# A two-layer decoder with routed experts: tiles of the expert stage are loaded quarter by quarter, in the order in which their rows become complete, and results go through a ring of six buffers

## The chip, the cores and the metric

The kernel runs on one core of a Trainium2 chip. The metric is the device time of one execution in microseconds; the median of three runs of the kernel before is 1233.73 us (1232.64 to 1234.37). Engines are named as in the profile: PE (TensorE) for matmuls, DVE (VectorE), ACT (ScalarE), POOL (GpSimd) and SP (SyncE, which here only issues DMAs).

## What is computed

The reference is a decoder with two layers on x of 32 batches x 128 tokens x 128 channels. Each layer is a mixer, a cross attention and a feed-forward part, each on a normalised x and added to it. The change lies in the feed-forward part of layer 0, a mixture of 8 experts in which each token goes to its two best:

```python
logits = xf @ router_w.T                          # 4096 tokens, 8 experts
probs = softmax(logits); topk_probs, topk_idx = top_k(probs, 2)
topk_probs = topk_probs / sum(topk_probs)
combine = zeros((N, E)).at[arange(N)[:, None], topk_idx].add(topk_probs)
h = gelu_new(einsum('nc,ech->neh', xf, w_fc) + b_fc)      # 128 -> 512
out = einsum('neh,ehc->nec', h, w_proj) + b_proj          # 512 -> 128
y = einsum('nec,ne->nc', out, combine)
```

## The kernel before

The program is a chain of blocks with a barrier between them: load, time mix, attention 0, experts, state space, attention 1, ffn. The function `experts` is the block around the change. Names: B = 32 batches, T = 128 tokens, E = 8 experts, `RQ` = 4 quarters of `RB` = 8 batches, `CH` = 4, `W` = `TILE` = 512 rows, `NT` = 23 tiles.

The block has three parts.

1. Routing. By quarters of batches, DVE normalises, PE computes router scores (`route`), DVE finds each token's two experts (`top_two`), PE counts how many rows each expert has so far (`count`), and DVE turns that into slots (`find_slots`). Slots of one expert are consecutive: an expert's first 512 rows, in order of batches, are its first tile, and so on. When a quarter has its slots, POOL scatters its normalised rows from `h_rows` to the DRAM buffer `sorted_h` by indirect DMA: 8 batches x 2 choices = 16 DMAs of 128 rows a quarter, 64 in all. After the last quarter `find_tiles` computes for each of the 23 tile numbers the expert (`expert_of`) and the 512-row spot in `sorted_h` (`spot_of`), expert by expert. 23 is the most that can be needed; the numbers left over process an unused spot.
2. While POOL still scatters, PE and ACT compute keys and values of the context for layer 1 (`context`, unrelated to the experts).
3. The tiles. SP loads for tile n the expert's first weights (`load_fc`), its second weights (`load_proj`) and its 512 rows (`load_rows`), each into one of two buffers. PE turns the rows (`turn`, L1696), does 12 matmuls of the hidden layer (`hidden`), 12 of the output (`output`) and turns the result back (`turn_back`, L1721). ACT and DVE split operands into high and low halves; DVE scales the result into `y_rows` (`rows`, L1528), and POOL scatters it to `sorted_y` with 4 indirect DMAs (L1398). The engines' programs are software pipelines made by `skewed`, in which a stage with lag k works on tile n + k in slot n: on PE the order in a slot is turn(n+2), hidden(n+1), output(n), turn_back(n-1), on DVE it ends in rows(n-2). The middle of each pipeline is a hardware loop over pairs of tiles.

Each engine runs its own instructions in program order, so a wait holds all that is behind it on that engine. The waits that the change touches are these:

```python
if n == 0: sp.wait_ge(scattered, B * 2 * 16)      # load_rows: all 64 scatters have landed
dve.wait_ge(stored[p], it * CH * 16)              # rows: result n - 2 has landed (two buffers)
pool.wait_ge(dy.sem, dy.done(it, f"r{p}"))        # before the 4 result DMAs of tile n
```

After the tiles SP waits until all results have landed and loads them back in 8 DMAs (L1384), DVE adds them to x (`join`, L1565), and the block ends.

Of the kernel before, what the change touches and what calls it, by code (L numbers as in the profile page):

```python
# [15 lines left out]
CH = 4  # L16
# [320 lines left out]
def skewed(eng, turns, items, *stages, count=None):  # L337
# [37 lines left out]
    late = min(late, turns - early)  # L375
# [471 lines left out]
def attention_block(nc, mem, ctx, layer, v_mask_in, tokens, split):  # L847
# [13 lines left out]

    causal = layer == 0
# [34 lines left out]
    masks = sem("masks")  # L897
    setup = sem("setup") if causal else None
    cleared, padded = sem("cleared"), sem("padded")
    bias_pe, bias_dve = sem("bias_pe"), sem("bias_dve")  # L900
    weights_made = None if causal else sem("ffn_weights")
    rows_loaded = [sem("v_rows0"), sem("v_rows1")]
# [4 lines left out]
    k_split = sem("k_split")  # L907
# [26 lines left out]
    with nc.Block() as block:  # L934
        @block.sync
        def _(sp):
# [5 lines left out]
            sp.wait_ge(cleared, 1)  # L942
# [5 lines left out]
            sp.wait_ge(masks, 16)  # L948
            for p in range(2):
                sp.wait_ge(rows_loaded[p], NIT * ROWS_IN)  # L950

        @block.gpsimd
        def _(pool):
# [5 lines left out]
            pool.wait_ge(masks, 16)  # L959
            pool.memset(prob[:, :, 4 * GS:SPAN], 0.0).then_inc(padded, 1)  # L960
            pool.wait_ge(bias_dve, 2)
# [6 lines left out]
            pool.wait_ge(k_split, 2)  # L968

            def masked(it, n):  # L970
# [7 lines left out]
                pool.wait_ge(rows_loaded[p], it * ROWS_IN + ROWS_IN)  # L978
# [19 lines left out]
        def _(dve):  # L998
# [7 lines left out]
            if causal:  # L1006
                dve.wait_ge(bias_pe, 1)
# [3 lines left out]
            dve.wait_ge(bias_pe, 2)  # L1011
# [4 lines left out]
            dve.wait_ge(k_split, 1)  # L1016
# [27 lines left out]
        def _(act):  # L1044
# [26 lines left out]
            act.wait_ge(k_split, 2)  # L1071
# [38 lines left out]
        def _(pe):  # L1110
# [17 lines left out]
            pe.wait_ge(bias_dve, 1)  # L1128
            pe.matmul(bank(6)[:, C:2 * C], mem.ones[0:1, :], bias_row[0:1, :], start=True, stop=True).then_inc(bias_pe, 1)
            pe.wait_ge(bias_dve, 2)  # L1130
# [9 lines left out]
            pe.wait_ge(padded, 1)  # L1140
            pe.wait_ge(masks, 16)
# [62 lines left out]
MOE_CONST = [("tri", T), ("place", B), ("expert_base", E), ("keep", E * (RB + 1)), ("steps", SPOTS_OF_ONE), ("tile_no", NT), ("unused", NT * CH)]  # L1204
# [9 lines left out]
def experts(nc, mem, ctx, ctx_in, tokens, w_moe, moe_const, sorted_h, sorted_y):  # L1214
# [26 lines left out]
    hid = h_rows.rearrange("p b c -> p (b c)")[:, 0:2 * 4 * W].rearrange("p (q k w) -> p q k w", q=2, k=4)  # L1241
# [4 lines left out]
    y_rows = mem.take(2, CH, C)  # L1246
# [5 lines left out]
    spot_of = mem.take(NT).bitcast(mybir.dt.int32)  # L1252
    code_of = mem.take(NT)
# [7 lines left out]
    routing = mem.xl[:, :, :].rearrange("p b c -> p (b c)")  # L1261
    used = [0]
# [19 lines left out]
    over = temp(E, SPOTS_OF_ONE)  # L1282
    tiles, tiles_end = temp(E), temp(E)
    passed, passed_tiles = temp(NT, E), temp(NT, E)
    owner, before, spot = temp(NT), temp(NT), temp(NT)
# [3 lines left out]
    norm = Norm(nc, mem, ctx, "moen", mem.x)  # L1289
    context = Context(nc, mem, ctx, 1, tokens, *kv_views(mem.kv1[:, :]), 6)  # L1290
    const_loaded = sem("const_loaded")
# [3 lines left out]
    ds = Steps(sem("slots"), "place total share1 share2 more all picked1 picked2 where slots")  # L1295
    dn = Steps(sem("tiles"), "over tiles end passed owner moved before first spot spots experts codes")
    scattered = sem("scattered")
# [40 lines left out]
    with nc.Block() as block:  # L1338
        @block.sync
        def _(sp):  # L1340
# [11 lines left out]
            def load_rows(n):  # L1352
                it, p = turn_of(n)
                if n == 0:
                    sp.wait_ge(scattered, B * 2 * 16)
# [3 lines left out]
                spots = sorted_h.rearrange("(s p j) c -> s p (j c)", p=128, j=CH)  # L1359
                sp.dma_start(raw_h[:, p].rearrange("p j c -> p (j c)"), spots[bass.ds(at, 1)].rearrange("a p w -> p (a w)")).then_inc(h_loaded[p], 16)  # L1360
# [19 lines left out]
            for p in range(2):  # L1380
                sp.wait_ge(stored[p], (NT + 1 - p) // 2 * CH * 16)
# [18 lines left out]

        @block.vector
        def _(dve):
# [40 lines left out]
            def find_slots(q):  # L1443
# [12 lines left out]
                dve.wait_ge(er.sem, er.done(0, f"ranks{q}"))  # L1456
                dve.tensor_tensor(slot_all[q], ranks(q)[:, :, 0:RB].rearrange("p e b -> p b e"),
# [9 lines left out]
            def find_tiles():  # L1467
# [3 lines left out]
                counts = ranks(RQ - 1)[:, :, RB:RB + 1].broadcast_to([128, E, SPOTS_OF_ONE])  # L1471
                dve.tensor_tensor(over, counts, part["steps"].unsqueeze(1).broadcast_to([128, E, SPOTS_OF_ONE]), ALU.is_gt).then_inc(dn.sem, 1)
                after("over")
                dve.tensor_reduce(tiles, over, AX.X, ALU.add).then_inc(dn.sem, 1)
                after("tiles")
                dve.tensor_tensor_scan(tiles_end, mem.ones[:, 0:E], tiles, 0.0, ALU.mult, ALU.add).then_inc(dn.sem, 1)
                after("end")
                dve.tensor_tensor(passed, tiles_end.unsqueeze(1).broadcast_to([128, NT, E]),
# [905 lines left out]
```

## Time and profile before

| what | value |
|---|---|
| median of 3 runs | 1233.73 us |
| the profiled execution: its own time | 1233.32 us |
| its span (first to last instruction) | 1231.5 us |
| busy: PE, DVE, ACT, POOL | 71%, 69%, 59%, 33% |
| granted TensorE clock, mean | 0.834 |
| from POOL's first scatter to its last (start) | 434.4 to 514.2 us |
| tiles on PE, first turn to last turn back | 520.3 to 676.9 us |
| result DMAs of POOL | 544.3 to 689.3 us |

The busy shares are means over stages with different limits. The change can be read only in the stretch from 411 us (end of attention 0) to 711 us (start of the state space block). Times in rows are from the start of the span; for each row of a timeline they are start, duration, engine, line, operation, output <- input, count, and in brackets the time that the engine sat idle before it with what ended that.

### The profile page before, as it was taken

The numbers are of one execution on the slowest core, as the hardware profiler recorded it, in microseconds if no ns is written. First come the engines' busy times: TensorE is split into PE (matmuls) and PEld (weight loads), VectorE is DVE, ScalarE is ACT, GpSimd is POOL, SyncE is SP. The second block draws the span as 40 slices with busy tenths as digits, with TensorE's granted clock in tenths as the row PEclk, the third lists the DMA queues.
The fourth block names the chain that finished last, engine by engine and source line by source line (L and its number), as shares of the span: only waits on it lengthen the run. The fifth ranks groups of instructions, "written<-read, shape, count | busy, mean of one in ns | idle before, by whom it ended". The sixth has DMA issues, their size and how long they took to land. (4 is left out here: it accounts for less than half of the span.)

```text
span 1231.5 us, 24331 instructions
## 1 busy us (share of the span) xinstructions
PE 871.4 (71%) x7376; PEld 608.6 (49%) x7376; DVE 852.5 (69%) x1668; ACT 730.6 (59%) x1257; POOL 408.8 (33%) x456
## 2 busy tenths in 40 slices
PE   2873997589999772099999066678579998394007
PEld 1442676366666662078887033346256776142007
DVE  4999775256666570089998478877877776666994
ACT  3974643567777422088887058734468887277774
POOL 0000002346655167528888200000566665000000
PEclk9985898889999757599999579559879999597558
DMA  8900001101110013245552400000101010000002
GB/s 316 385 30 0 1 0 38 52 23 38 28 37 6 18 62 94 78 132 162 165 162 91 158 1 1 0 0 1 48 22 44 22 42 3 0 0 1 0 0 68
DMA packets 60303, 71.64 MB, mean 58 GB/s; under 512 B 6081, under 2 KB 39297, under 8 KB 60098
## 3 DMA queue, kind: packets, MB, share of 16 engines
q1 hardware_dynamic: 55088, 59.96, 15.9%
q0 software_dynamic: 4992, 10.36, 2.4%
q8 instruction: 39, 0.64, 0.2%
q10 hardware_dynamic: 146, 0.36, 0.1%
q14 instruction: 38, 0.31, 0.1%
HBM read 30.55 MB, written 30.02 MB: 49 GB/s over the span
## 5 line engine op out<-in xcount | busy, mean ns | idle before, releaser
L1024 DVE TENSOR_REDUCE attention<-psum 128x16 f32<-128x1232 f32 x64 | 92.3, 1442 | 101.0 <-PE psum L1155 100.9
L1398 POOL DMA_INDIRECT sorted_y<-experts x92 | 117.2, 1274 | 56.9 <-DVE experts L1528 29.1
L1104 ACT ACTIVATE attention<-psum 128x512 f32<-128x512 f32 x192 | 111.0, 595 | 36.6 <-PE psum L1162 36.1
L1162 PE MATMUL psum<-pack,attention 128*128 128x128 f32 x768 | 113.8, 285 | 6.6 <-ACT attention L1104 1.6
L958 POOL MEMSET attention<- 128x3072 f32 x2 | 5.3, 2660 | 338.6 <-POOLq L480 186.9
L1178 PE MATMUL psum<-attention 128*32 128x128 f32 x3072 | 112.3, 279 | 6.5
L1085 ACT ACTIVATE attention<-attention 128x1232 f32<-128x1232 f32 x64 | 78.9, 1232 | 45.1 <-DVE attention L1027 45.0
L1162 PEld LDWEIGHTS psum<-pack,attention 128*128 128x128 f32 x768 | 83.9, 143 | 30.5 <-issue 16.4
L1027 DVE TENSOR_TENSOR attention<-psum,attention 128x1232 f32<-128x1232 f32 x64 | 92.2, 1441 | 2.9
L1178 PEld LDWEIGHTS psum<-attention 128*32 128x32 f32 x3072 | 74.3, 109 | 38.4 <-ACT attention L1104 24.4
L980 POOL TENSOR_TENSOR attention<-attention 128x384 f32<-128x384 f32 x64 | 64.9, 1014 | 38.2 <-PE psum L1178 38.2
L1688 PE MATMUL psum<-experts_split 128*128 128x512 f32 x184 | 75.2, 409 | 1.0 <-DVE experts_split L1551 0.4
L1392 POOL DMA_INDIRECT sorted_h<-experts x64 | 61.6, 962 | 39.2 <-DVE experts L1465 20.0
L1690 PE MATMUL psum<-experts_split 128*128 128x512 f32 x184 | 72.7, 395 | 0.0
L1689 PE MATMUL psum<-experts_split 128*128 128x512 f32 x184 | 72.5, 394 | 0.0
L2089 PE MATMUL psum<-pack,ffn 128*1 128x128 f32 x5 | 1.8, 352 | 87.5 <-DVE ffn L2074 87.5
L993 POOL TENSOR_TENSOR x_res<-x_res,x_norm 128x128 f32<-128x128 f32 (+1 forms) x64 | 29.3, 458 | 91.7 <-ACT x_norm L1097 91.7
L1633 ACT ACTIVATE experts<-psum,experts 128x512 f32<-128x512 f32 x92 | 56.3, 700 | 2.3 <-PE psum L1690 2.3
L1155 PE MATMUL psum<-scores_split 32*128 32x308 f32 x768 | 46.3, 344 | 12.0 <-POOL scores_split L976 6.5
L239 ACT ACTIVATE rs<-rs 128x32 f32<-128x32 f32 x10 | 2.3, 229 | 81.6 <-DVE rs L208 71.9
L1696 PE MATMUL psum<-pack,experts 128*128 128x128 f32 x92 | 14.8, 286 | 49.0 <-DMA experts<-sorted_h 49.0
L2265 PE MATMUL psum<-ffn 128*128 128x512 f32 x96 | 45.5, 625 | 0.8 <-ACT ffn L2192 0.8
(321 smaller groups left out, 2299.3 us busy)
## 6 DMA issues: line engine op xcount, KB each, us to landing
sorted_h<-time_mix SPq DMA_DIRECT2D x65, 264.0 KB, 3.9
experts<-sorted_h SPq DMA_DIRECT2D x23, 264.0 KB, 3.2
experts<-in_w_moe SPq DMA_DIRECT2D x23, 260.0 KB, 2.7
experts<-in_w_moe SPq DMA_DIRECT2D x23, 256.0 KB, 3.0
attention<-attention SPq DMA_DIRECT2D x16, 154.0 KB
attention<-kv SPq DMA_DIRECT2D x16, 154.0 KB
pack<-in_pack SPq DMA_DIRECT2D x1, 2364.5 KB, 13.3
x_norm<-sorted_y SPq DMA_DIRECT2D x4, 512.0 KB, 5.4
```

What stands on the lines that cost most here:

```text
L980: pool.tensor_tensor(vm[:, n % 2], v_rows[:, p, b], v_mask, ALU.mult).then_inc(g.sem, 1)
L1024: dve.tensor_reduce(by_group(mx[:, n % 2].unsqueeze(2))[:, :, :, 0], scores, AX.X, ALU.max).then_inc(d.sem, 1)
L1027: dve.tensor_tensor(by_group(shifted[:, n % 2]), scores, by_group(mx[:, n % 2].unsqueeze(2).broadcast_to([128, H, S])), ALU.subtract).then ...
L1085: act.activation(prob[:, n % 2, 0:4 * GS], shifted[:, n % 2].rearrange("p h s -> p (h s)"), ACT.Exp, scale=ATT_SCALE).then_inc(a.sem, 1)
L1104: act.activation(pT[:, k], bank(4 + (NK * n + k) % 2), ACT.Copy).then_inc(af.sem, 1)
L1162: last = pe.transpose(bank(4 + (NK * n + k) % 2)[:, grp * T:(grp + 1) * T], prob[:, n % 2, grp * GS + 128 * k:grp * GS + 128 * k + 128], m ...
L1178: last = pe.matmul(bank(6 + n % 2)[rows, at:at + T], lhs[:, k, rows], pT[:, k, grp * T:(grp + 1) * T], start=(k == 0), stop=(k == NK - 1))
L1392: pool.indirect_dma_start(sorted_h, bass.IndirectOffsetOnAxis(slots[:, k, b:b + 1], 0), h_rows[:, b, :], None).then_inc(scattered, 16)
L1398: pool.indirect_dma_start(sorted_y, bass.IndirectOffsetOnAxis(dest[:, n, j:j + 1], 0), y_rows[:, p, j, :], None).then_inc(stored[p], 16)
L1688: pe.matmul(out, w_hi, x_lo, start=start, stop=False)
L1689: pe.matmul(out, w_lo, x_hi, start=False, stop=False)
L1690: return pe.matmul(out, w_hi, x_hi, start=False, stop=stop)
```

## The change

Five edits belong together.

- `find_tiles` now also computes from the counts of every quarter (`totals`, kept by a copy in `find_slots`) how many quarters a tile needs, numbers the tiles by that need instead of by expert, and gives a third table, `need_of`. It has 33 steps instead of 12.
- `scattered` becomes one semaphore a quarter. POOL waits for the quarter before, after the sixth scatter of the next, and counts `filled` up. `load_rows(n)` waits for `filled` >= need of tile n, where before the first load waited for all.
- `y_rows` has `YB` = 6 buffers instead of 2. POOL waits after the DMAs of tile n for those of tile n - 1 and counts `gone` up; `rows` waits for that.
- Because the ring's index is n % 6, DVE's tile pipeline is written out in full (`unrolled=True`) instead of looping. PE's and ACT's stay loops.
- `hid` moves from the memory of `h_rows` (which is now still being read when tiles run) to that of the routing tables; the context's buffers share memory with the ring. The constants grow by 64 words, and the attention blocks of both layers share some semaphores (their waits count on from layer 0).

```diff
@@ skewed
-    late = min(late, turns - early)
+    late = turns - early if unrolled else min(late, turns - early)
@@ experts
-    y_rows = mem.take(2, CH, C)
+    y_rows = mem.take(YB, CH, C)
...
             def load_rows(n):
                 it, p = turn_of(n)
-                if n == 0:
-                    sp.wait_ge(scattered, B * 2 * 16)
+                quarters = sp.value_load(need_of[0:1, n:n + 1], min_val=1, max_val=RQ)
                 sp.wait_ge(eh.sem, eh.done(it - 1, f"t{p}"))
                 sp.wait_ge(dq.sem, dq.done(it - 1, f"weight{p}"))
                 at = sp.value_load(spot_of[0:1, n:n + 1], min_val=0, max_val=SPOTS - 1)
                 spots = sorted_h.rearrange("(s p j) c -> s p (j c)", p=128, j=CH)
+                sp.wait_ge(filled, quarters)
...
-            for p in range(2):
-                sp.wait_ge(stored[p], (NT + 1 - p) // 2 * CH * 16)
+            sp.wait_ge(gone, YB + NT)
...
         def _(pool):
+            pool.sem_inc(gone, YB)
+            rows_of_quarter = RB * 2 * 16
             for q in range(RQ):
                 pool.wait_ge(ds.sem, ds.done(q, "slots"))
-                for b in range(q * RB, (q + 1) * RB):
+                for i in range(RB):
+                    b = q * RB + i
                     for k in range(2):
                         pool.indirect_dma_start(sorted_h, bass.IndirectOffsetOnAxis(slots[:, k, b:b + 1], 0), h_rows[:, b, :],
-                                                None).then_inc(scattered, 16)
+                                                None).then_inc(scattered[q], 16)
+                    if q and i == 2:
+                        pool.wait_ge(scattered[q - 1], rows_of_quarter)
+                        pool.sem_inc(filled, 1)
+            pool.wait_ge(scattered[RQ - 1], rows_of_quarter)
+            pool.sem_inc(filled, 1)
+
+            def landed(n):
+                it, p = turn_of(n)
+                pool.wait_ge(stored[p], (it + 1) * CH * 16)
+                pool.sem_inc(gone, 1)
+
             for n in range(NT):
                 it, p = turn_of(n)
                 pool.wait_ge(dy.sem, dy.done(it, f"r{p}"))
                 for j in range(CH):
-                    pool.indirect_dma_start(sorted_y, bass.IndirectOffsetOnAxis(dest[:, n, j:j + 1], 0), y_rows[:, p, j, :],
+                    pool.indirect_dma_start(sorted_y, bass.IndirectOffsetOnAxis(dest[:, n, j:j + 1], 0), y_rows[:, n % YB, j, :],
                                             None).then_inc(stored[p], 16)
+                if n:
+                    landed(n - 1)
+            landed(NT - 1)
...
+                dve.tensor_tensor(owned, by_tile(number), part["tile_no"].unsqueeze(2).broadcast_to([128, NT, SPOTS_OF_ONE * E]),
+                                  ALU.is_equal).then_inc(dn.sem, 1)
+                after("owned")
+                dve.tensor_tensor(owned, owned, by_tile(table), ALU.mult).then_inc(dn.sem, 1)
+                after("chosen")
+                dve.tensor_reduce(found, owned, AX.X, ALU.add).then_inc(dn.sem, 1)
...
             def rows(it, p, final=False):
                 dve.wait_ge(eb.sem, eb.done(it, f"b{p}"))
-                dve.wait_ge(stored[p], it * CH * 16)
+                n = it * 2 + p
+                dve.wait_ge(gone, n + 1)
...
-            skewed(dve, TURNS, 2, (1, bias), (0, low), (-2, rows), (1, proj_low), (2, fc_low), (2, places), (2, rows_low), count=NT)
+            skewed(dve, TURNS, 2, (1, bias), (0, low), (-2, rows), (1, proj_low), (2, fc_low), (2, places), (2, rows_low), count=NT, unrolled=True)
```

On POOL, where the third quarter's scatters and the first results stand (`moe_slots` are DVE's slots, `moe_out_dve` DVE's `rows`, `x5` means five alike), the program before has

```order
L1392 DMA sorted_h<-experts 33280x132 [waits moe_slots]
L1392 DMA sorted_h<-experts 33280x132 x15
L1398 DMA sorted_y<-experts 19968x128 [waits moe_out_dve]
L1398 DMA sorted_y<-experts 19968x128 x3
L1398 DMA sorted_y<-experts 19968x128 [waits moe_out_dve]
L1398 DMA sorted_y<-experts 19968x128 x3
```

and the changed one

```order
L1409 DMA sorted_h<-experts 33280x132 [waits moe_slots]
L1409 DMA sorted_h<-experts 33280x132 x5
L1409 DMA sorted_h<-experts 33280x132 [waits moe_scattered2]
L1409 DMA sorted_h<-experts 33280x132 x9
L1426 DMA sorted_y<-experts 19968x128 [waits moe_scattered3,moe_out_dve]
L1426 DMA sorted_y<-experts 19968x128 x3
L1426 DMA sorted_y<-experts 19968x128 [waits moe_out_dve]
L1426 DMA sorted_y<-experts 19968x128 x3
L1426 DMA sorted_y<-experts 19968x128 [waits moe_stored0,moe_out_dve]
L1426 DMA sorted_y<-experts 19968x128 x3
```

No DMA of POOL moved against another: the 64 scatters still stand ahead of the 92 result DMAs. What came in are waits, the one after the last scatter (`moe_scattered3`) and one a tile for the landing of an earlier tile.

On DVE, in the middle of the tiles, before (the end of the loop's body; ISA and REGISTER_ALU are the loop's register work):

```order
L1528 ISA
L1528 TENSOR_TENSOR experts<-psum,experts 128x512
L1546 TENSOR_TENSOR experts_split<-experts,experts_split 128x512
L1554 REGISTER_ALU
L1555 TENSOR_TENSOR experts_split<-experts,experts_split 128x512
L1536 ISA
L1536 SCALAR_TENSOR_TENSOR experts<-experts 128x4
L1537 REGISTER_ALU
L1538 ISA x2
L1538 TENSOR_TENSOR experts<-experts 128x4
```

and the same place in the changed program:

```order
L1599 TENSOR_TENSOR experts<-psum,experts 128x512
L1617 TENSOR_TENSOR experts_split<-experts,experts_split 128x512
L1626 TENSOR_TENSOR experts_split<-experts,experts_split 128x512
L1607 SCALAR_TENSOR_TENSOR experts<-experts 128x4
L1609 TENSOR_TENSOR experts<-experts 128x4
```

The order of the work is the same; the register instructions between are gone. Ahead of the tiles, `find_tiles` on DVE in the changed program has two operations and a reduction over 23 x 64 = 1472 elements:

```order
L1536 SCALAR_TENSOR_TENSOR x_norm<-x_norm,experts 128x64
L1538 TENSOR_TENSOR experts<-x_norm,experts 128x1472
L1541 TENSOR_TENSOR experts<-experts,x_norm 128x1472
L1543 TENSOR_REDUCE x_norm<-experts 128x23
L1545 TENSOR_SCALAR x_norm<-x_norm 128x23
```

In their place the program before had, from the same point, operations of at most 184 elements.

## Rows read from the trace of the kernel before

**Rows 1.** The page: costliest groups: busy, mean ns, idle before, releaser.
```profile
L1398 POOL DMA_INDIRECT sorted_y<-experts x92 | 117.2, 1274 | 56.9 <-DVE experts L1528 29.1
L1392 POOL DMA_INDIRECT sorted_h<-experts x64 | 61.6, 962 | 39.2 <-DVE experts L1465 20.0
```
**Rows 2.** Timeline of POOL: scatters and result DMAs, the first and last of each.
```profile
434.40 1.14 POOL L1392 DMA_INDIRECT sorted_h<-experts  x1 [19.98 <-DVE experts L1465]
435.85 0.95 POOL L1392 DMA_INDIRECT sorted_h<-experts  x1 [0.30 <-issue]
...
514.24 0.96 POOL L1392 DMA_INDIRECT sorted_h<-experts  x1 [0.30 <-issue]
544.33 1.15 POOL L1398 DMA_INDIRECT sorted_y<-experts  x1 [29.13 <-DVE experts L1528]
...
551.03 0.96 POOL L1398 DMA_INDIRECT sorted_y<-experts  x1 [0.30 <-issue]
...
688.30 0.96 POOL L1398 DMA_INDIRECT sorted_y<-experts  x1 [0.30 <-issue]
```
**Rows 3.** Timeline of SP: loads of rows of tiles 0, 5 and 8, results back.
```profile
517.31 1.50 SPq L1360 DMA_DIRECT2D experts<-sorted_h  x2
541.55 0.33 SPq L1360 DMA_DIRECT2D experts<-sorted_h  x1
560.97 0.33 SPq L1360 DMA_DIRECT2D experts<-sorted_h  x1
690.55 2.04 SPq L1384 DMA_DIRECT2D x_norm<-sorted_y  x4
```
**Rows 4.** Timeline of all engines, 592 to 597 us: one steady tile.
```profile
592.61 1.23 DVE L1517 TENSOR_TENSOR experts_split<-experts,experts_split 128x1024 fp32r<-128x1024 f32 x1
592.78 1.90 POOL L1398 DMA_INDIRECT sorted_y<-experts  x1 [0.30 <-issue]
593.75 0.69 DVE L1519 CAST experts_split<-experts 128x1024 fp32r<-128x1024 f32 x1
594.47 1.23 DVE L1521 TENSOR_TENSOR experts_split<-experts,experts_split 128x1024 fp32r<-128x1024 f32 x1
594.98 1.56 POOL L1398 DMA_INDIRECT sorted_y<-experts  x1 [0.30 <-issue]
596.84 0.96 POOL L1398 DMA_INDIRECT sorted_y<-experts  x1 [0.30 <-issue]
```
**Rows 5.** A stretch of steady tiles: length, busy us of PE, PEld, DVE, ACT, POOL; clock, DMA share, GB/s.
```profile
580.00:600.00 20.00, 20.00 (x99) 16.41 (x98) 19.02 (x37) 16.91 (x29) 16.34 (x13) 1.00 0.54 166
```
**Rows 6.** Timeline of DVE: `find_tiles`, the first operation of a tile, the last result.
```profile
454.42 0.34 DVE L1481 TENSOR_REDUCE x_norm<-x_norm 128x23 f32<-128x184 f32 x1
456.17 0.20 DVE L1493 TENSOR_SCALAR experts<-experts 128x23 f32<-128x23 int32 x1
474.34 0.69 DVE L1555 TENSOR_TENSOR experts_split<-experts,experts_split 128x512 fp32r<-128x512 f32 x1 [17.98 <-ACT experts_split L1626]
680.51 0.69 DVE L1528 TENSOR_TENSOR experts<-psum,experts 128x512 f32<-128x512 f32 x1 [4.36 <-DMA sorted_y<-experts]
```
**Rows 7.** PE's turns (L1696): the first, and two of consecutive steady tiles.
```profile
520.27 1.09 PE L1696 MATMUL psum<-pack,experts 128*128 128x128 f32 x4 [48.72 <-DMA experts<-sorted_h]
547.30 0.60 PE L1696 MATMUL psum<-pack,experts 128*128 128x128 f32 x4
553.67 0.60 PE L1696 MATMUL psum<-pack,experts 128*128 128x128 f32 x4
```
**Rows 8.** DMA to landing (min/median/max) of L1392, L1360, L1398, in this order.
```profile
DMA to landing us min/median/max: 2.3/2.3/3.9
DMA to landing us min/median/max: 2.9/3.2/3.3
DMA to landing us min/median/max: 2.2/2.8/4.4
```

More of the change, by code:

```diff
@@ L1252, in experts @@
     spot_of = mem.take(NT).bitcast(mybir.dt.int32)
+    need_of = mem.take(NT).bitcast(mybir.dt.int32)
     code_of = mem.take(NT)
@@ L1281, in experts @@
     gap, odds, total, share1 = ([temp(RB) for q in range(RQ)] for i in range(4))
[L1282 to L1285, printed above, removed]
+    totals = temp(RQ, E)
+    over, target, missing, table, number = (temp(SPOTS_OF_ONE, E) for i in range(5))
+    which, order = (temp(RQ, SPOTS_OF_ONE * E) for i in range(2))
+    less = temp(RQ - 1, SPOTS_OF_ONE, E)
+    found, down, need, spot, empty, owner = (temp(NT) for i in range(6))
     halves = (routing, h_rows.rearrange("p b c -> p (b c)"))
@@ L1294, in experts @@
     dt = Steps(sem("top_two"), "max1 is1 rank1 first1 one1 cand max2 gap is2 rank2 first2 one2 chosen carry passing")
-    ds = Steps(sem("slots"), "place total share1 share2 more all picked1 picked2 where slots")
-    dn = Steps(sem("tiles"), "over tiles end passed owner moved before first spot spots experts codes")
-    scattered = sem("scattered")
+    ds = Steps(sem("slots"), "place total share1 share2 more totals all picked1 picked2 where slots")
+    dn = Steps(sem("tiles"), "over target less0 less1 less2 some missing is1 is2 is3 is4 which order ordered number placed owned chosen found "
+               "down need spot empty moved spots needs eighth owner last experts codes")
+    scattered = [sem(f"scattered{q}") for q in range(RQ)]
+    filled, gone = sem("filled"), sem("gone")
     h_loaded, f_loaded, p_loaded = ([sem(f"{n}_loaded{p}") for p in range(2)] for n in "hfp")
@@ L1469, in after @@
                     dve.wait_ge(dn.sem, dn.done(0, name))
[L1471 to L1476, printed above, removed]
@@ new lines, in find_tiles @@
+                steps = part["steps"].unsqueeze(2).broadcast_to([128, SPOTS_OF_ONE, E])
+                counts = by_spot(totals[:, RQ - 1])
+                dve.wait_ge(ds.sem, ds.done(RQ - 1, "totals"))
+                dve.tensor_tensor(over, counts, steps, ALU.is_gt).then_inc(dn.sem, 1)
+                dve.scalar_tensor_tensor(target, steps, float(TILE), counts, ALU.add, ALU.min).then_inc(dn.sem, 1)
+                after("target")
+                for q in range(RQ - 1):
+                    dve.tensor_tensor(less[:, q], target, by_spot(totals[:, q]), ALU.is_gt).then_inc(dn.sem, 1)
@@ new lines, in find_tiles @@
+                after("less1")
+                dve.scalar_tensor_tensor(missing, less[:, 0], 1.0, less[:, 1], ALU.add, ALU.add).then_inc(dn.sem, 1)
+                after("some")
+                dve.tensor_tensor(missing, missing, less[:, 2], ALU.add).then_inc(dn.sem, 1)
+                after("missing")
+                for q in range(RQ):
+                    dve.tensor_scalar(which[:, q], flat(missing), float(q + 1), None, ALU.is_equal).then_inc(dn.sem, 1)
+                after(f"is{RQ}")
@@ new lines, in find_tiles @@
+                after("need")
+                dve.scalar_tensor_tensor(spot, need, -128.0, found, ALU.mult, ALU.add).then_inc(dn.sem, 1)
+                dve.tensor_scalar(empty, found, 0.0, float(SPOTS - 1), ALU.is_equal, ALU.mult).then_inc(dn.sem, 1)
+                after("empty")
+                dve.tensor_tensor(spot, spot, empty, ALU.add).then_inc(dn.sem, 1)
+                after("moved")
+                dve.tensor_copy(spot_of, spot).then_inc(dn.sem, 1)
+                dve.tensor_scalar(need_of, need, 1.0, None, ALU.max).then_inc(dn.sem, 1)
```

105 lines of the change are left out of this document (64 added, 41 removed).

## The prediction

> **What bounds the stage now.** I read the costliest groups first, then POOL's timeline, then SP's, then one steady tile on all engines.
>
> The groups show that POOL issues 64 scatters of rows at a mean of 962 ns and 92 scatters of results at 1274 ns [rows 1]. In the timeline the 64 are an unbroken chain: from the second (435.85) to the last (514.24) there are 62 steps, 1.264 us each, 0.30 of it between two instructions [rows 2]. The last ends at 515.20; SP loads the first rows at 517.31, after they have landed [rows 3, 8]. PE turns its first tile at 520.27 after 48.72 us without work [rows 7], and POOL, idle for 29.13 us, begins the results at 544.33 [rows 2].
>
> From there the timeline shows that every one of the 91 further result DMAs starts 0.30 us after the one before: POOL never waits again until 689.26 [rows 2]. So the end of the stage is set by POOL's own queue. Undisturbed, 92 issues would take 92 x 1.264 = 116.3 us, to 660.6; they take 144.9. The other 28.6 us are stretched issues. One steady tile shows which: the issue at 592.78 takes 1.90 instead of 0.96, the one at 594.98 takes 1.56, and both began while DVE ran a 128x1024 operation on two SBUF operands (L1517 from 592.61, L1521 from 594.47) [rows 4]. Taking 0.96 off their ends leaves 593.72 and 595.58, the moments at which those two DVE operations end (start plus about 1.14, the distance from L1517 to L1519). So an issue that begins under one of them waits for its end. That costs 0.94 + 0.60, about 1.5 us a tile, and 4 issues take 6.5 us instead of 5.06. PE and DVE have the same pace: in 580 to 600 PE is busy 20.0 and DVE 19.0 of 20 us [rows 5], and a tile took PE 6.37 us early on [rows 7].
>
> The change's real effect is then on POOL: it removes the gap 515.2 to 544.33, if tiles can run early enough to keep POOL supplied.
>
> **Which tiles can run early.** This depends on data alone. Routing the reference's own inputs gives, for experts 0 to 7, these rows after two quarters: 472, 315, 571, 594, 704, 387, 539, 514; after three: 713, 454, 847, 829, 1032, 634, 853, 782. So 5 tiles of 512 are complete after two quarters, 3 more (8) after three, 13 need the fourth, 2 are empty.
>
> **The first gate.** `filled` reaches 2 after the 6th scatter of quarter 2: 434.40 + 38 x 1.264 = 482.5. The longer `find_tiles` may stretch scatters before that. From 454.42 to 456.37 eight small steps took 0.24 us each [rows 6]; elements cost (1.23 - 0.34) / (1024 - 184) = 1.06 ns each [rows 4, 6]. 33 steps, four of 256 and three of 1472 elements, come to about 13 us, and DVE is done near 466.5; its next work was at 474.34 [rows 6], so 8 us of cover hide it. Without it each us would move only the tiles, which have slack against POOL (below). Two of the 1472-element operations have two SBUF operands and last 1.7 us, longer than POOL's step, so each catches an issue, for 0.4 to 1.7 us: 2.1 for both. The gate opens at 484.7, SP loads at 485.0 instead of 517.31: **all tile work moves 32.3 us earlier**.
>
> **The later gates.** SP loaded tile 5's rows at 541.55 and tile 8's at 560.97 [rows 3], now due at 509.2 and 528.7. Gate 3 opens after 54 scatters, 502.7 + 2.1 + at most 2.6 of stretch = 507.4; gate 4 at 525.0 (next sum). Neither holds SP, and PE's chain stays whole. Behind a held load on SP would stand the next tile's weights, then PE's turn, and behind that output(n) and turn_back(n-1).
>
> **The sum, on POOL.**
> - First scatter 434.40, plus 0.1 for the copy of totals ahead of it.
> - 64 scatters undisturbed, 80.8: 515.3. Plus 2.1 (find_tiles): 517.4.
> - Tiles 0 to 3 now run on DVE under the scatters. At a period of 6.37 (DVE's register work is gone, so PE sets it) a locked POOL makes 4 issues per tile and loses 6.37 - 5.06 = 1.3 each: 5.2, to 522.6.
> - New wait for the last quarter's landing, 2.3 [rows 8], plus 0.1: 525.0. Until now that wait stood on SP beside an idle POOL.
> - 92 results undisturbed, 116.0: 641.0.
> - 19 tiles on DVE beside them, 1.3 each, 24.7: **665.7**, against 689.26.
>
> Supply holds: result 0 is ready at 544.3 - 32.3 = 512, result n at 512 + 6.4n, while POOL reaches result n at 525 + 6.4n, always 13 us (two tiles) later. That backlog is why two buffers would not do: `rows(n)` would wait for result n - 2, landed at 525 + 6.4(n - 1) + 2.8 = 521.4 + 6.4n. With six it waits for n - 6, at 496 + 6.4n, which is past. The waits for landing of tile n - 1 (2.8 us median, 4.4 at most [rows 8]) lie under tile n's 5 us of issues. `need_of` adds one register load to each of SP's row loads; SP issues rows 3.2 us before they land and a whole tile before PE needs them, so nothing. The final hop POOL to SP adds about 0.2 to the 1.3 us between last issue and first load back (689.26 to 690.55 [rows 2, 3]). What follows is the same work, 23.6 - 0.2 = 23.4 us earlier.
>
> Against the profiled execution's own 1233.3 (span 1231.5) that gives 1209.9; the median of the runs is 0.4 higher: **1210**.
>
> **A rule against these rows.** The Trainium skill ("SBUF — State Buffer", Who interferes with whom) says that copies and casts in a two-port mode lock descriptor generation out, and infers that `tensor_tensor` does not, since it takes only the read interface. Here the two issues end 0.96 us after the end of a TENSOR_TENSOR, the second with no cast near it, so I go by the rows. By the rule only L1519 (0.69 us) would count: at most 0.7 us a tile instead of 1.3, and 23 x 0.6 = 14 us less in the sum, an estimate of 1196.
>
> **Rivals.**
> - *POOL catches up with DVE* (0.19). POOL now has a backlog and could meet the 1024-element operations less often. For: the stretch depends on where in DVE's period an issue starts. Against: POOL had no waits before either, so it already ran at its own pace, and two operations 1.9 us apart [rows 4] catch one issue each. If it were so, the last result is DVE's: `rows(22)` stood at 680.51 after 4.36 us of waiting for the ring [rows 6], so it could run near 677, now 677 - 32.3 - 1.8 (18 tiles x 0.1) = 642.9; plus 0.7 and 4.8 of issues, 648.4: 40.9 - 0.2 earlier, 1193. Everything between 1193 and 1202 belongs here.
> - *More stretch or a late gate* (0.07). If all 23 tiles cost the full 1.5 and find_tiles 3.4, the sum grows by 5.9, to 1216. A gate that holds PE costs nothing until result supply is 13 us late. Up to 1231.
> - *Slower: the gate opens only at the end* (0.03). If the needs come out wrong, or the first tile in line needs quarter 4, nothing runs early: rows at 525.2 instead of 517.3, the same 172 us from there to the end, about 1241. It decides as soon as the first tile's need is 4. The counts above speak against it.
> - *Slower or nothing: POOL waits for landings* (0.03). Each tile's DMAs must land before the next tile's are followed by others. Landing hides as long as it is under about 6.4 us; at x it costs 23 (x - 6.4), which eats the gain at x = 7.4. The longest was 4.4 [rows 8].
>
> **How the numbers follow.** The forecast, 1202 to 1217, has 0.68: its ends are a stretch of 1.0 a tile (23 x 0.3 = 7 less) and the 5.9 above. The range 1198 to 1217 adds the upper part of the first rival, about 0.12, and so holds 0.80. About 0.2% is what a measurement of this kernel can tell from no change: faster 0.94, within 0.2% 0.02, slower 0.04 (the last rival is split over the last two).
>
> **What would show it.** Right: POOL's 156 issues in one chain from 434.5 to about 666 with a single gap of some 2.5 us near 523; two stretched issues a tile; first rows loaded near 485; PE without a wait at the tiles 5 and 8; `rows` without waits; find_tiles near 13 us, ending before 474. Wrong: a mean of the results' issues far from 1.22 us, PE waiting for rows of later tiles, scatters stretched by more than 8 us in all, or a later block that changes its length.

## The result and the profile after

| | before | after |
|---|---|---|
| median of the runs | 1233.18 us (1232.48 to 1234.37, 4 runs) | 1205.06 us (1202.04 to 1206.62, 4 runs) |
| ratio, 95% interval | | 0.9769, 0.9751 to 0.9787 |
| profiled execution: own time | 1233.32 us | 1202.04 us |
| its span | 1231.5 us | 1200.2 us |

The kernel is 28.1 us faster; the forecast was 1210, so 23.7. The profiled execution of after is the fastest of its four and lies 3 us under their median. So distances between two events of one profile are compared below, and medians with medians.

First the costliest groups of the kernel after (columns as in [rows 1]).

```profile
L1426 POOL DMA_INDIRECT sorted_y<-experts x92 | 109.2, 1187 | 30.1 <-issue 21.3
L1409 POOL DMA_INDIRECT sorted_h<-experts x64 | 67.7, 1057 | 39.3 <-DVE experts L1497 20.1
```

The scatters (L1409) are slower than in [rows 1], 1057 against 962 ns, since tiles now run beside them too; the results (L1426) are faster, 1187 against 1274, since fewer tiles are left to run beside them. The idle time ahead of the results has gone from 56.9 to 30.1 us, and nearly all that is left is the 0.30 between two instructions.

The timeline of POOL, in the places of [rows 2]: the first scatter, those under `find_tiles`, the first three under tiles, the join between the kinds, one steady tile, the end.

```profile
433.85 1.14 POOL L1409 DMA_INDIRECT sorted_h<-experts  x1 [20.07 <-DVE experts L1497]
...
458.38 1.42 POOL L1409 DMA_INDIRECT sorted_h<-experts  x1 [0.30 <-issue]
460.11 1.42 POOL L1409 DMA_INDIRECT sorted_h<-experts  x1 [0.31 <-issue]
...
476.99 0.95 POOL L1409 DMA_INDIRECT sorted_h<-experts  x1 [0.30 <-DMA sorted_h<-experts]
...
490.93 1.56 POOL L1409 DMA_INDIRECT sorted_h<-experts  x1 [0.30 <-issue]
...
519.14 1.58 POOL L1409 DMA_INDIRECT sorted_h<-experts  x1 [0.30 <-issue]
523.06 1.32 POOL L1426 DMA_INDIRECT sorted_y<-experts  x1 [2.35 <-DVE experts L1599]
...
555.75 0.96 POOL L1426 DMA_INDIRECT sorted_y<-experts  x1 [0.30 <-DMA sorted_y<-experts]
557.02 1.69 POOL L1426 DMA_INDIRECT sorted_y<-experts  x1 [0.31 <-issue]
559.01 1.56 POOL L1426 DMA_INDIRECT sorted_y<-experts  x1 [0.30 <-issue]
560.88 0.96 POOL L1426 DMA_INDIRECT sorted_y<-experts  x1 [0.30 <-issue]
...
659.10 0.96 POOL L1426 DMA_INDIRECT sorted_y<-experts  x1 [0.31 <-issue]
```

From the first scatter to the end of the last issue POOL's chain now takes 226.2 us (433.85 to 660.06) instead of 254.9 (434.40 to 689.26). The gap of 29.13 us is down to 2.35. The releaser printed there, DVE L1599, had been done for some 20 us; what ended last is the landing of the last scatters. Two stretched issues a tile are still there.

SP's loads of rows (tiles 0 and 1, then 8) and of the results, as in [rows 3], and PE's first turns, as in [rows 7]:

```profile
477.13 2.04 SPq L1375 DMA_DIRECT2D experts<-sorted_h  x2
522.50 0.34 SPq L1375 DMA_DIRECT2D experts<-sorted_h  x1
661.39 2.04 SPq L1398 DMA_DIRECT2D x_norm<-sorted_y  x4
```
```profile
480.33 1.09 PE L1767 MATMUL psum<-pack,experts 128*128 128x128 f32 x4 [9.29 <-DMA experts<-sorted_h]
482.04 1.12 PE L1767 MATMUL psum<-pack,experts 128*128 128x128 f32 x4 [0.62 <-DMA experts<-sorted_h]
486.70 0.60 PE L1767 MATMUL psum<-pack,experts 128*128 128x128 f32 x4
```

The first rows are loaded 40.2 us earlier than before, at 477.13 instead of 517.31, and PE's wait for them is 9.29 instead of 48.72 us. Tiles thus begin 40 us earlier, while the results are loaded back only 29.2 us earlier (661.39 against 690.55). The remaining 11 us show on DVE, which is done with the last tile long before the results are back:

```profile
632.65 0.69 DVE L1599 TENSOR_TENSOR experts<-psum,experts 128x512 f32<-128x512 f32 x1 [0.81 <-PE psum L1792]
665.37 2.20 DVE L1636 TENSOR_TENSOR x_res<-x_res,x_norm 128x512 f32<-128x512 f32 x3 [32.03 <-DMA x_norm<-sorted_y]
```

In the kernel before that wait was 13.26 us, 18.8 less. 11 us of the difference are those by which POOL has fallen behind the tiles. The rest is that the tiles themselves now take 7.7 us less, from the first load to the last `rows` (155.5 instead of 163.2): the last result no longer waits 4.36 us for a buffer [rows 6], and DVE's period is shorter (below). When the last tile is done at 633.3, POOL still has 21 issues ahead of it, 27 us. So at the end of the stage all wait for POOL.

### The profile page after: what moved, and what is told of

Same layout as the page of the kernel before. It is cut to its first block and busy times, and to the rows that moved or that the text cites. A ratio compares the mean times of both kernels' runs of the same rounds, so it can differ in the third digit from the quotient of the medians.

```text
span 1200.2 us, 24179 instructions
## 1 busy us (share of the span) xinstructions
PE 865.7 (72%) x7376; PEld 606.4 (51%) x7376; DVE 862.2 (72%) x1691; ACT 730.8 (61%) x1257; POOL 406.7 (34%) x456
## 5 line engine op out<-in xcount | busy, mean ns | idle before, releaser
L1426 POOL DMA_INDIRECT sorted_y<-experts x92 | 109.2, 1187 | 30.1 <-issue 21.3
L1409 POOL DMA_INDIRECT sorted_h<-experts x64 | 67.7, 1057 | 39.3 <-DVE experts L1497 20.1
L998 POOL TENSOR_TENSOR x_res<-x_res,x_norm 128x128 f32<-128x128 f32 (+1 forms) x64 | 29.2, 457 | 92.0 <-ACT x_norm L1102 92.0
L1704 ACT ACTIVATE x_norm<-psum,experts 128x512 f32<-128x512 f32 x92 | 56.3, 699 | 1.1 <-PE psum L1761 1.0
L1160 PE MATMUL psum<-scores_split 32*128 32x308 f32 x768 | 46.4, 344 | 12.3 <-POOL scores_split L981 7.0
L981 POOL TENSOR_TENSOR scores_split<-x_norm,pack 128x308 fp32r<-128x308 f32 x64 | 45.6, 713 | 0.0
```

## The experiments

All ratios are to the kernel before, run beside each kernel on the same chip. Its medians there were 1234.33 us beside after again, all gates late, two buffers and split, 1233.28 beside the two-buffer kernel with DVE in a loop and before, split, and 1233.32 beside the others. So a difference between two kernels that did not run side by side is uncertain by about 1 us. "Chain" is POOL's, from the start of its first scatter to the end of its last issue, in the profile of that kernel. "Period" is the mean distance of DVE's `rows` from tile 5 to tile 18.

| kernel | median (range, runs) | ratio, 95% interval | chain | period |
|---|---|---|---|---|
| before | 1233.18 (1232.48 to 1234.37, 4) | | 254.9 | 6.53 |
| after | 1205.06 (1202.04 to 1206.62, 4) | 0.9769 (0.9751 to 0.9787) | 226.2 | 6.37 |
| after again | 1205.17 (1204.68 to 1206.77, 5) | 0.9769 (0.9756 to 0.9782) | 227.7 | 6.37 |
| all gates late | 1229.68 (1229.46 to 1231.32, 5) | 0.9968 (0.9955 to 0.9981) | 251.5 | 6.37 |
| no order by need | 1229.79 (1228.62 to 1231.49, 10) | 0.9971 (0.9959 to 0.9983) | 250.5 | 6.37 |
| two buffers | 1206.69 (1204.86 to 1207.78, 5) | 0.9776 (0.9763 to 0.9789) | 228.6 | 6.37 |
| two buffers, DVE in a loop | 1209.42 (1207.73 to 1211.64, 5) | 0.9804 (0.9791 to 0.9818) | 231.9 | 6.54 |
| gate behind the 12th scatter | 1206.08 (1203.99 to 1206.49, 5) | 0.9775 (0.9757 to 0.9792) | 227.5 | 6.39 |
| wait moved | 1205.78 (1204.14 to 1207.51, 5) | 0.9779 (0.9759 to 0.9798) | 226.3 | 6.39 |
| split | 1192.25 (1190.84 to 1193.78, 5) | 0.9662 (0.9648 to 0.9675) | 212.9 | 6.40 |
| split and wait moved | 1192.12 (1187.87 to 1193.5, 5) | 0.9659 (0.9637 to 0.9682) | 212.7 | 6.42 |
| before, split | 1238.16 (1236.1 to 1238.73, 7) | 1.0033 (1.0021 to 1.0044) | 258.5 | 6.73 |

### After again

The changed kernel as it is, for the spread beside the others.

> The changed kernel once more, for the spread of its runs and a second profile. Its first four runs went from 1202.0 to 1206.6 us, those of before only from 1232.5 to 1234.4. If the spread lies in the expert stage, POOL's last result issue will end at another time than 660.1 us; if it lies behind it, the expert stage will repeat to 0.5 us and the distance from there to the end of the span (540.1 us in the first profile) will differ by up to 4 us. I expect the latter, and a median near 1205.

The median is as expected, but the place of the spread was not what I had expected. This profile's span is 3.9 us longer than the first one's. Of that 0.8 lie ahead of the first scatter, 1.5 in POOL's chain (227.7 instead of 226.2) and only 1.6 behind its last issue (541.7 instead of 540.1). Between two profiles of one and the same kernel the chain moves by 1.5 us, so a difference of that size between two experiments is read from the medians, or not at all.

### All gates late: what the early gates are worth

```diff
-                sp.wait_ge(filled, quarters)
+                sp.wait_ge(filled, RQ)
```

> The changed kernel with every load of rows waiting for all four quarters, as before; the order by need, the ring of six and the unrolled DVE program stay. Theory 1: scatters are undisturbed but for find_tiles and end at 516, the first rows are loaded at 518.4, POOL idles 27 us, begins results at 545.5 and ends near 687; the time is 1230 +- 2, so that nearly all of the gain is the early gates, and ring and unrolling together are worth about 3 us. A rival: the ring or the unrolled program carry 8 us or more of the 28, and the time is 1225 or less.

With order, ring and written-out pipeline kept, the early gates alone are worth 1229.68 - 1205.17 = 24.5 us. The timeline of its POOL has the old gap again:

```profile
545.06 1.15 POOL L1426 DMA_INDIRECT sorted_y<-experts  x1 [28.25 <-DVE experts L1599]
```

What is left, 4.6 us against the 1234.33 of the kernel before, belongs to the ring and the written-out pipeline together.

### No order by need: gates without the renumbering

```diff
-dve.tensor_scalar(which[:, q], flat(missing), float(q + 1), None, ALU.is_equal)
+dve.tensor_scalar(which[:, q], flat(missing), float(0 if q == 0 else 9), None, ALU.is_gt)
```

The tiles are numbered expert by expert again; each is still loaded at its own need.

> The changed kernel with tiles numbered by spot instead of by need; each still waits only for the quarters it needs. The first two tiles in that order need three quarters and four, and loads are issued in order, so tile 1 holds PE until 519 to 520. Expected 1230 +- 1.5, the same as with all gates closed to the end (1229.7): without the order the gates are worth nothing. Rival: the gates alone give a part, under 1226.

```profile
496.70 20.77 SPq L1375 DMA_DIRECT2D experts<-sorted_h  x2
```

The two loads of this row of SP's timeline are of the first two tiles. The earliest starts at 496.70, but the pair lasts 20.77 us, since the other one waits for its quarter; the first result is issued at 542.55. The renumbering is no refinement of the gates: without it they bring nothing, 1229.79 against 1229.68.

### Two buffers, and two buffers with DVE in a loop

```diff
-            sp.wait_ge(gone, YB + NT)
+            sp.wait_ge(gone, RING + NT)      # RING = 2
-            pool.sem_inc(gone, YB)
+            pool.sem_inc(gone, RING)
-y_rows[:, n % YB, ...]
+y_rows[:, n % RING, ...]
```

> The changed kernel with two result buffers in use instead of six (the other four stay allocated); gates, order and unrolled DVE program stay. Theory 1 (POOL's queue is the bound, and it only needs the next result ready when it comes to it): DVE and PE stop after two results until 531 us, then follow POOL at one tile each 6.4 us or less; POOL's issues still form one chain and end at 660 +- 3, the time stays within 3 us of 1205, and DVE shows waits for the landing of results. Theory 3 (the tiles' own chain is the bound, and the six buffers carry the gain): the tiles fall back by 13 us and the time grows by 8 to 15 us.

Between the medians lie 1206.69 - 1205.17 = 1.5 us. The ranges and the intervals of the two kernels overlap, so this is not told apart from nothing. The waits of this kernel (engine, tile and line waited for: total, times, longest):

```profile
DVE experts L1600 <- POOLq L1421: 19.0, 3, 14.2
PE psum L1793 <- DVE experts L1600: 14.8, 2, 11.4
```

DVE really is held up at the ring, once for 14.2 us, and PE behind it. That wait begins at 517.4 us, when the tiles are ahead of POOL, and ends at 531.6, after POOL's first result (issued at 525.49) has landed. The tiles then stay behind: the last `rows` starts at 655.5 instead of 632.65. POOL finds every result ready all the same: its chain has the one gap of 2.2 us.

The second kernel takes the written-out pipeline out as well:

```diff
-            skewed(dve, TURNS, 2, ..., (2, rows_low), count=NT, unrolled=True)
+            skewed(dve, TURNS, 2, ..., (2, rows_low), count=NT)
```

> The changed kernel with two result buffers in use and DVE's tiles in a loop again, so that of the change only the gates, the order by need and POOL's landing waits are left. Known so far: six buffers against two, with DVE written out, 1.5 us between medians; ring and writing out together, 4.6 us beside late gates. Theory (POOL makes four issues a tile, so it is clocked by DVE's tile period, and DVE's register instructions lengthen that period by a little over 0.1 us in some 20 tiles): 1206.7 + 3 = about 1210, ratio 0.980, and the chain of POOL near 231 us instead of 228.6. Rival (PE alone sets the period, DVE's register work hides behind it): no loss against two buffers written out, 1206 to 1207.

1209.42, as the first theory said: writing DVE out is worth 2.7 us by the medians (about 3.5 by the ratios, as the two ran on different chips). DVE's period is 6.54 in the loop and 6.37 written out; over 19 tiles that is 3.2 us, and the chains differ by 3.3 (231.9 and 228.6). POOL issues no faster or slower by itself. It follows DVE's period.

### Split: the stretch of POOL's issues

```diff
-dve.tensor_tensor(hid_lo[:, p, 0:2], hid[:, p, 0:2], f(hid_hi[:, p, 0:2]), ALU.subtract)
+dve.tensor_tensor(hid_lo[:, p, 0], hid[:, p, 0], f(hid_hi[:, p, 0]), ALU.subtract)
+dve.tensor_tensor(hid_lo[:, p, 1], hid[:, p, 1], f(hid_hi[:, p, 1]), ALU.subtract)
```

and the same for 2:4. Two operations of 128x1024 become four of 128x512; the cast of 128x1024 between them stays.

> The two 128x1024 subtractions of DVE a tile (low halves of the hidden layer) are each written as two of 128x512; the values are the same. Theory 1 (POOL's own queue sets the end of the stage, and an issue that begins under a DVE operation with two SBUF operands waits for that operation's end): the longest such operation is 0.6 us instead of 1.14, so a tile stretches POOL's issues by 0.5 to 0.9 us instead of 1.3, POOL's chain ends 9 to 16 us earlier (644 to 651), and the time falls by 9 to 14 us. Theory 2 (only the cast locks POOL out, 0.7 us a tile): the stretched issues stay as they are, 1.3 us a tile, and the time changes by under 1 us. Theory 3 (the chain of tiles on DVE and PE sets the end): DVE has two instructions more a tile, the time stays or grows by up to 3 us.

It is 12.9 us faster than the changed kernel, and the mean of a result's issue falls from 1187 to 1035 ns. POOL catches up with DVE, as this part of its timeline shows:

```profile
616.71 1.15 POOL L1426 DMA_INDIRECT sorted_y<-experts  x1 [1.38 <-DVE experts L1601]
...
619.44 1.03 POOL L1426 DMA_INDIRECT sorted_y<-experts  x1 [0.30 <-issue]
620.78 1.01 POOL L1426 DMA_INDIRECT sorted_y<-experts  x1 [0.30 <-issue]
623.17 1.15 POOL L1426 DMA_INDIRECT sorted_y<-experts  x1 [1.38 <-DVE experts L1601]
```

From 616.7 on POOL waits 1.38 us for each result. It has 10 issues left at the last `rows` instead of 21: 11 x 1.264 = 13.9 us less, with that `rows` 1.1 us later in the block.

### Before, split: the same edit without the change

> The kernel before with the two subtractions of 128x1024 each written as two of 128x512, nothing else. In the changed kernel this same edit gave 12.9 us. Theory (the large operations hold POOL's issues back, and POOL sets the end only as long as tiles are ready before it): here no tile is ahead of POOL, since the tiles begin late, so the gain ends where POOL has caught up with DVE. The last result was held back 4.36 us by the ring and could have run near 677 instead of 680.5; 0.7 for the operation and 4.8 for four issues give 682.5 instead of 689.3: 6 to 7 us less, about 1227, ratio 0.995, with POOL waiting for DVE at most tiles. Rival 1 (the split speeds up DVE or PE themselves): 12 to 13 us less, about 1221. Rival 2 (a two-operand operation does not hold issues back): 1233, no change.

My expectation missed: 1238.16, slower by 4.9 us, where I had said 1227. Its timeline of POOL and DVE over one tile:

```profile
593.08 1.16 POOL L1398 DMA_INDIRECT sorted_y<-experts  x1 [1.38 <-DVE experts L1530]
...
594.54 0.96 POOL L1398 DMA_INDIRECT sorted_y<-experts  x1 [0.30 <-issue]
...
595.81 1.36 POOL L1398 DMA_INDIRECT sorted_y<-experts  x1 [0.30 <-issue]
...
596.85 0.80 DVE L1520 CAST experts_split<-experts 128x1024 fp32r<-128x1024 f32 x1
597.47 1.01 POOL L1398 DMA_INDIRECT sorted_y<-experts  x1 [0.30 <-issue]
...
599.86 1.15 POOL L1398 DMA_INDIRECT sorted_y<-experts  x1 [1.38 <-DVE experts L1530]
```

The stretch is smaller here too (11.5 us over all results instead of 28.9), and in its place POOL waits 1.38 us for DVE at 19 tiles. So in the kernel before the tile period was the bound, not POOL: the stretched issues filled time in which POOL would have waited. The edit even costs, since DVE's period grows from 6.53 to 6.73. There are two more operations a tile: four of 0.60 us take about 0.1 more than two of 1.14. And in 19 of the 23 tiles the cast lasts 0.80 instead of the 0.69 of [rows 4], those in which an issue of POOL begins under its end. 19 x 0.2 = 3.8 us; the chain is 3.7 us longer. In the changed kernel the same edit lengthens the period only from 6.37 to 6.40. DVE's tiles are written out there, and fewer casts (9 of 23) are hit.

### Wait moved, alone and with the split

The wait for the last quarter's scatters goes from ahead of result 0 to behind its four DMAs, where POOL already waits for landings:

```diff
-            pool.wait_ge(scattered[RQ - 1], rows_of_quarter)
-            pool.sem_inc(filled, 1)
...
+                if n == 0:
+                    pool.wait_ge(scattered[RQ - 1], rows_of_quarter)
+                    pool.sem_inc(filled, 1)
                 if n:
                     landed(n - 1)
```

> The changed kernel with POOL's wait for the landing of the last quarter put behind the four DMAs of result 0 instead of ahead of them. The gap between the last scatter and the first result was 2.35 us. Theory 1 (POOL's chain is the bound): the gap becomes 0.3 us, the chain ends 2.0 us earlier and the time falls by 2.0 +- 0.7 us against the changed kernel (1205.2). Rival: the fourth gate opens later by the time POOL needs for four more DMAs, tile 8 and what follows come later, and the time stays.

> Both edits together: the subtractions in halves, and POOL's last landing wait behind result 0. With the halves alone POOL caught up with DVE near 610 us and then waited for DVE's results (0.65 and three times 1.38 us), so the 2 us should be gone by then: 1192.3 less 0 to 0.7 us. If the gain adds up in full (1190.0), POOL's catching up is not what those waits were.

Alone it missed: 1205.78, no gain over 1205.17. The timeline of POOL shows that the gap has indeed gone,

```profile
520.48 1.56 POOL L1409 DMA_INDIRECT sorted_h<-experts  x1 [0.30 <-issue]
522.35 0.96 POOL L1423 DMA_INDIRECT sorted_y<-experts  x1 [0.30 <-issue]
```

but from there POOL makes four issues in each of DVE's periods, just as it does without the edit, only one issue (1.3 us) further ahead, and that lead is inside the spread. (The last gate opens about a microsecond later, and PE then waits 1.27 us for tile 8.) With the split it gives nothing beyond the split, 1192.12 against 1192.25: there DVE's tiles set the pace, and an earlier POOL only waits for them from 581 us on instead of from 610.

### Gate behind the 12th scatter

```diff
-                    if q and i == 2:
+                    if q and i == 5:
```

The wait for the quarter before, and the count of `filled`, stand behind the 12th scatter of the quarter instead of behind the 6th.

> The changed kernel with the wait and the count of a quarter behind the twelfth scatter of the next quarter instead of the sixth. My prediction took the gate to open when the engine has done the scatters ahead of it (482.5 plus stretch); it opened at 477. Theory 4 (POOL's sequencer runs some five DMAs ahead of its engine, so a wait between DMAs is passed at the landing or some five DMAs early): rows of tile 0 are loaded near 484 to 486. Rival (the count is not tied to the place of the wait): again at 477. If only the engine's own order counted: near 492. The time: tiles begin 7 us later, but POOL would reach result 0 no earlier; theory 1 says +0 to +2 us against 1205.2, theory 3 (tiles' own chain) says +7.

```profile
477.50 2.04 SPq L1375 DMA_DIRECT2D experts<-sorted_h  x2
```

Nothing moved: SP loads at 477.50 (477.13 in the kernel after). At that moment POOL has begun 33 scatters, while the wait stands behind number 44. So the sequencer that carries out POOL's waits and counts ran at least ten DMAs ahead of the issues in the profile's rows, more than the five I had supposed. Between the 6th and the 12th scatter the place of the gate in POOL's program does not matter; it opens when the last scatter of the quarter has landed.

## Why the prediction was near, and where it was wrong

The mechanism held: the gap on POOL closes, its chain becomes the bound, and two stretched issues a tile remain. The terms on POOL, predicted and measured in the profile after:

| step | predicted | measured | difference |
|---|---|---|---|
| first scatter | 434.5 | 433.85 | -0.65 |
| `find_tiles`: stretch of scatters | 2.1 | 1.3 | -0.8 |
| tiles beside the scatters | 5.2 | 4.9 | -0.3 |
| landing of the last quarter | 2.4 | 2.35 | -0.05 |
| tiles beside the results | 24.7 | 20.9 | -3.8 |
| end of the last issue | 665.7 | 660.06 | -5.6 |

**The results' stretch** was the term that was off. I charged it for 19 tiles at 1.3 us. In the trace 34 of the large operations (17 tiles) begin after 523.06, 33 issues are stretched, and they make 20.9 us. About one tile of the difference (1.3 us) is the earlier gate. The other is a miscount: I placed a tile's large operations at its `rows`, but `low` has lag 0 and `rows` lag -2, so `low` of tile n runs two slots earlier, and 6 of the 23 pairs, not 4, were over when the results began. Some of the first 12 such operations then caught no issue. What is left of the 3.8 us, 1.2, is the price of a tile: 20.9 / 17 = 1.23 us instead of 1.3.

**The gate** was predicted for 484.7 and SP's load for 485.0; it came at 477.1. I placed the wait where it stands among the DMAs. The last experiment shows that POOL's sequencer is well ahead of them, so the gate opens at the landing: scatter 32 begins at 474.46, and 2.7 us later SP loads, against a median landing of 2.3 us in [rows 8]. Tiles moved 40 us instead of 32.3. POOL was the bound, so the 8 us became backlog and gave only the one tile of stretch just named.

**find_tiles** ran from 452.99 to 464.77, 11.8 us instead of about 13, hidden by 9.05 us of cover. Two scatters waited for the ends of its two large operations, 0.46 us each, and one 0.33 us under the scan; I had priced a catch at about the middle of 0.4 to 1.7.

**The later gates** cost nothing, as predicted: tile 8's load was issued at 522.50, the moment at which gate 4 opened, and PE turned its rows at 525.70 without a wait. It was close: two experiments that opened it one to two microseconds later (loads at 523.60 and 524.66) have PE waiting 1.27 and 1.14 us there, which cost nothing either.

**"Two buffers would not do"** was wrong. I had counted that `rows(n)` would be late against its own schedule, which it was by 14.2 us, and not asked whether POOL would run out of results. It had a backlog of 13 us by my own sum.

**"The end of the stage is set by POOL's own queue"**, said of the kernel before, was wrong too, and so was the argument from it against the first rival, that POOL "already ran at its own pace". The experiment on the kernel before shows it. A chain without waits [rows 2] looked like a bound, but a stretched issue took exactly the time that a wait would have taken: at every `rows` from tile 0 to tile 19 the number of issues begun had grown by 4. [rows 5] held the other reading, PE busy for 20.0 of 20 us and DVE 19.0, with its register instructions not counted. The forecast survived this because in the changed kernel POOL has its backlog and is the bound, and because that kernel's period, 6.37, was taken right. That 6.37 was partly luck: it was one distance early in the tiles of the kernel before, whose mean period was 6.53. The difference is what the written-out pipeline brings.

**The first rival** (POOL catches up with DVE, near 1193) did not happen in the changed kernel, and happened with the split, at nearly the rival's time (1192). That the times agree is partly luck. The last `rows` of that kernel ends at 637.9, where the rival had 643.6; but the last ones are 4.7, 2.3 and 1.5 us apart, POOL needs 5.06 a tile, and so it ends 12.3 us behind the last result and not 4.8.

**Outside the block.** The profiled execution gained 31.3 us: 0.55 ahead of the first scatter, 28.65 in POOL's chain, and 2.1 behind the load back of the results (29.2 there, 31.3 at the end). From the end of POOL's last issue to the end of the span it took between 540.1 and 543.4 us in the twelve profiles (542.2 before, 540.1 after) without following any edit, and the first scatter began between 433.3 and 437.3. I take these 2 us as spread; what makes it stays open. By medians, the parts are: gates with the order by need 24.5, the written-out pipeline 2.7, the ring 1.5, together 28.7 against 28.1 measured; the two small ones are each uncertain by about 1 us.

**The rule that spoke against the rows** would have given 1196. I counted, over ten profiles of this case (all but two buffers with DVE in a loop, and before, split), what ran on DVE when an issue of POOL began, and how much longer than 0.96 us it took:

| DVE operation under which the issue began | issues | left of it | issue longer by |
|---|---|---|---|
| none | 986 | | 0.01 |
| TENSOR_TENSOR 128x1024, two operands in SBUF | 327 | 0.67 | 0.64 |
| TENSOR_TENSOR 128x1472, two operands in SBUF | 18 | 0.50 | 0.46 |
| TENSOR_TENSOR_SCAN 128x256, two operands in SBUF | 9 | 0.38 | 0.28 |
| TENSOR_TENSOR 128x512, two operands in SBUF | 111 | 0.14 | 0.10 |
| TENSOR_TENSOR 128x512, one operand in PSUM | 42 | 0.21 | 0.00 |
| TENSOR_REDUCE 128x1472 | 9 | 0.50 | 0.00 |
| CAST 128x1024, one operand in SBUF | 19 | 0.10 | 0.05 |

(Both last columns are means in us; "left of it" is the time that the operation still had to run, without the 0.09 us by which its record overlaps the next one. Small operations, and issues that begin within 0.05 us of an operation's start, are counted under none. 168 issues began within 0.04 us of the start of one of the large operations on two SBUF operands, and were longer by only 0.06 us in the mean.) An issue that begins under an operation on two SBUF operands, once that has run for 0.05 us, waits for its end; with one operand in PSUM, and under the reduction, it does not. The row of the casts settles nothing: all 19 issues began some 0.6 us after the cast's start, at its very end, and all were longer by 0.05. The Trainium skill ("SBUF — State Buffer", Who interferes with whom) infers that `tensor_tensor` does not lock descriptor generation out; the measurement here says otherwise, and it decides. The split confirms it: it left the cast alone and still removed 14.0 of the 20.9 us of the results' stretch. Whether a cast also holds an issue back for its whole length no run here shows, as no issue began in the middle of one.

**The better version.** The changed kernel with the two subtractions split, with or without the moved wait, runs in 1192.1 to 1192.3 us, 0.966 of the kernel before. The steady stretch of the one with both edits (columns as in [rows 5]):

```profile
580.00:600.00 20.00, 20.00 (x102) 16.77 (x101) 19.69 (x44) 17.34 (x29) 13.11 (x13) 1.00 0.56 165
```

PE is busy for 20.00 and DVE for 19.69 of 20 us, POOL for 13.11. In the steady stretch the next gain has to come from the tile's own work; behind it stand the 12.3 us that POOL still takes after the last result.

## What to carry to other kernels

An engine without a wait is not yet the bound: ask what its instructions would do if they were short, and compare its rate with the engines that feed it; if they agree to the instruction (4 issues for each tile), one follows the other, and only removing the stretch shows which. The split brought 13 us where a backlog stood in front of POOL. Where POOL was fed just in time it brought nothing, and cost 5 us by making DVE's period longer. So after a change that moves the bound, edits that were worthless are worth another look. Early gates pay only with an order in which the first items pass them.

## What was not expected of the hardware

- POOL's sequencer carries out waits and counts at least ten indirect DMAs ahead of where its issues stand in the timeline (gate placed behind scatter 44, open when 33 had begun).
- Operations of VectorE on two SBUF operands hold an issue that begins under them back to their end, 0.64 us in the mean for 128x1024; a reduction of 128x1472 and operations with an operand in PSUM held none back (0.00 over 51 issues).
- It also works the other way, by less: in all profiles together 38 casts of 128x1024 took 0.80 us, those under whose end (some 0.6 us after the cast's start) an issue of POOL began; 205 casts that ran wholly beside an issue already in progress took 0.68 or 0.69.
